# Last chunk of a decoder layer: order of the routing work, output matrices and expert tables

### What does this kernel compute?

```python
x = layernorm(x + self_attention(x))           # 16 heads, position bias from a filter table
x = layernorm(x + cross_attention(x, ctx))     # 77 context rows per sequence
x = layernorm(x + ffn(x))
...
# ffn: 8 experts of width 512, the best 2 of each token, low-rank parts (rank 16) beside W1, W3 and W2
scores = softmax(xf @ Wg.T); top-2, weights normalised to sum 1
h1 = xf @ W1[e].T + (xf @ A1[e].T) @ B1[e].T + b1[e]      # h3 likewise
y_e = g @ W2[e].T + (g @ A2[e].T) @ B2[e].T + b2[e]       # g = silu(h1) * h3
y = sum over e of gates[t, e] * y_e
```

### What does the change do?

Three things are changed around the last chunk.

- Before, the chunk ahead of the last had its gates turned after the first two turns of the last chunk's outputs, and its experts were chosen between the last chunk's divisions. Now the gates are turned ahead of the last group of outputs, and the experts are chosen ahead of all four divisions.
- W2 is loaded plain by the SyncE queue, and TensorE adds it in: two products of W2 with the identity matrix start the sum in PSUM to which the low-rank products are added. ScalarE's copy then writes the whole sum back. The accumulating transfers on GpSimd's queue are gone. Before, all eight low-rank steps stood ahead of the last chunk's turn; now one stands ahead of the turn, one ahead of the ranks, and six behind the ranks.
- The tables are made by tile on the partitions (one row per tile, 8 experts wide), and a product with a matrix of ones spreads them over the partitions. Before, every partition worked on all 71 tiles and 7 experts. The expert of each tile is released ahead of the row numbers, and the third tile's weights wait for the first gather.

```diff
+def tabulate(nc, release, step, spread, known, ident, ro, ps, scratch):
 
     space = CrossSpace(scratch)
-    passed, part = space.take(P, NT, E_ - 1), space.take(P, NT, E_ - 1)
-    sums = [space.take(P, NT) for _ in range(4)]
-    second, valid = sums[1], sums[2]
+    begun, hot, part, picked = space.take(P, E_), space.take(P, E_), space.take(P, TABLES, E_), space.take(P, TABLES)
+    diagonal = space.take(NT, TABLES, NT)
+    row, second, valid = (space.take(P, NT) for _ in range(3))
     counts, both, count_i, tiles = ro["counts"], ro["both"], ro["count_i"], ro["tiles"]
-    jumps, gaps, number, dummy = ro["jumps"], ro["gaps"], ro["number"], ro["dummy"]
+    jumps, lane = ro["jumps"], ro["tokens"][:, 0:1]
     release(nc.vector.tensor_copy(counts[:, :, :].rearrange("p n e -> p (n e)"), ps[:, TT * RANKS:TT * RANKS + RANKS]))
+    nc.vector.tensor_scalar(jumps[:, 3, :], counts[:, 0, :], -1.0, float(T), ALU.mult, ALU.add)
     step(nc.vector.tensor_tensor(both[:, :], counts[:, 0, :], counts[:, 1, :], ALU.add))
     step(nc.vector.tensor_scalar(count_i[:, 0, :], both[:, :], float(P - 1), None, ALU.add))
     step(nc.vector.tensor_scalar(count_i[:, 1, :], count_i[:, 0, :], 7, None, ALU.arith_shift_right))
...
         a, b = b, ro["ends"][1 if b is ro["ends"][0] else 0]
     ends, begin = a, b
     step(nc.vector.tensor_tensor(begin[:, :], ends[:, :], tiles[:, :], ALU.subtract))
...
-    step(nc.vector.tensor_tensor(gaps[:, :, :], jumps[:, :, 1:E_], jumps[:, :, 0:E_ - 1], ALU.subtract))
-    step(nc.vector.tensor_tensor(passed, ro["slots"][:, :].unsqueeze(2).to_broadcast([P, NT, E_ - 1]),
-                                 ends[:, 0:E_ - 1].unsqueeze(1).to_broadcast([P, NT, E_ - 1]), ALU.is_ge))
-    step(nc.vector.tensor_reduce(sums[0], passed, AXX, ALU.add))
-    step(nc.vector.tensor_copy(ro["tile_expert"][:, :], sums[0][0:1, :]))
-    for n in range(4):
-        step(nc.vector.tensor_tensor(part, passed, gaps[:, n, :].unsqueeze(1).to_broadcast([P, NT, E_ - 1]), ALU.mult))
-        step(nc.vector.tensor_reduce(sums[n], part, AXX, ALU.add))
-    step(nc.vector.tensor_tensor(second, number[:, :], sums[1], ALU.subtract))
-    step(nc.vector.tensor_scalar(second, second, jumps[:, 1, 0:1], None, ALU.is_ge))
-    step(nc.vector.tensor_tensor(valid, number[:, :], sums[2], ALU.subtract))
-    step(nc.vector.tensor_scalar(valid, valid, jumps[:, 2, 0:1], None, ALU.is_lt))
...
-    step(nc.vector.tensor_copy(ro["row_of"][:, :], sums[0]))
+    nc.vector.tensor_scalar(begun, begin[:, :], lane, None, ALU.is_le)
+    nc.vector.scalar_tensor_tensor(out=jumps[:, 0, :], in0=begin[:, :], scalar=-float(P), in1=ro["region"][:, 0:E_],
+                                   op0=ALU.mult, op1=ALU.add)
+    nc.vector.scalar_tensor_tensor(out=jumps[:, 1, :], in0=begin[:, :], scalar=float(P), in1=counts[:, 0, :],
+                                   op0=ALU.mult, op1=ALU.add)
+    step(nc.vector.scalar_tensor_tensor(out=jumps[:, 2, :], in0=begin[:, :], scalar=float(P), in1=both[:, :],
+                                        op0=ALU.mult, op1=ALU.add))
+    step(nc.vector.scalar_tensor_tensor(out=hot, in0=ends[:, :], scalar=lane, in1=begun, op0=ALU.is_gt, op1=ALU.mult))
+    step(nc.vector.tensor_tensor(part, jumps[:, :, :], hot.unsqueeze(1).to_broadcast([P, TABLES, E_]), ALU.mult))
+    step(nc.vector.tensor_reduce(picked, part, AXX, ALU.add))
+    step(nc.vector.tensor_tensor(picked[:, 0:3], picked[:, 0:3], ro["slots"][:, :], ALU.add))
+    table = spread(nc.vector.tensor_tensor(diagonal, picked[0:NT, :].unsqueeze(2).to_broadcast([NT, TABLES, NT]),
+                                           ident[0:NT, 0:NT].unsqueeze(1).to_broadcast([NT, TABLES, NT]), ALU.mult))
+    known(nc.vector.tensor_copy(ro["tile_expert"][:, :], table[0:1, 4, :]))
+    nc.vector.tensor_scalar(valid, table[:, 2, :], lane, None, ALU.is_gt)
+    step(nc.vector.tensor_scalar(second, table[:, 1, :], lane, None, ALU.is_le))
+    step(nc.vector.tensor_tensor(row, second, table[:, 3, :], ALU.mult))
+    step(nc.vector.tensor_tensor(row, row, table[:, 0, :], ALU.add))
+    step(nc.vector.tensor_tensor(row, row, valid, ALU.mult))
+    step(nc.vector.tensor_tensor(row, row, ro["dummy"][:, :], ALU.add))
+    step(nc.vector.tensor_copy(ro["row_of"][:, :], row))
     nc.vector.tensor_scalar(ro["sign"][:, :], second, 2.0, -1.0, ALU.mult, ALU.add)
     step(nc.vector.tensor_scalar(ro["offset"][:, :], second, -1.0, 1.0, ALU.mult, ALU.add))
...
+def diagonal_of(scratch):
+
+    space = CrossSpace(scratch)
+    space.take(P, E_), space.take(P, E_), space.take(P, TABLES, E_), space.take(P, TABLES)
+    return space.take(NT, TABLES * NT)
+
+
+def table_of(ps):
+
+    return ps[:, P:P + TABLES * NT].rearrange("p (n s) -> p n s", n=TABLES)
...
-            for c in range(4, NCH):
-                keep_x2(c)
+            def load_w2(n):
+                q, i, _ = w2_pairs()[2 * n]
+                e = 4 * q + 2 * i
+                sp.wait_ge(att_filled, ATT * (NCH - 1) + (HG - 2, HG - 1, HG, ATT)[n])
+                if n == 2:
+                    sp.wait_ge(f2_loaded, 32)
+                elif n == 3:
+                    sp.wait_ge(ro["w2_loaded"], 16)
+                sp.dma_start(w2[:, e:e + 2, :, :], io["w2T"][e:e + 2].rearrange("e (k p) c -> p e k c", p=P)
+                             ).then_inc((f2_loaded, ro["w2_loaded"])[n % 2], 16)
+
+            keep_x2(4)
+            keep_x2(5)
+            load_w2(0)
+            keep_x2(6)
+            for n in range(1, 4):
+                load_w2(n)
+            keep_x2(NCH - 1)
...
-                if u == 0:
-                    pe.wait_ge(f2_loaded, 16)
                 if u < 2:
                     pe.wait_ge(exp_done, LOW // 2 + PAIRS * NCH - 1 + u)
                 else:
                     pe.wait_ge(late_copied, u - 1)
+                if u // 2 % 2 == 0:
+                    pe.wait_ge(f2_loaded, 16 * (u // 4 + 2))
+                else:
+                    pe.wait_ge(ro["w2_loaded"], 16 * (u // 4 + 1))
+                for r in range(2):
+                    nc.tensor.matmul(ps_l[u % 2][:, r, :], ident[:, :], w2[:, 4 * q + 2 * i + r, 2 * m:2 * m + 2, :],
+                                     start=True, stop=False)
                 for mm in range(2):
                     for r in range(2):
                         rows = slice(32 * (2 * i + r), 32 * (2 * i + r) + 32)
                         a = (2 * m + mm) * P
                         last = nc.tensor.matmul(ps_l[u % 2][:, r, mm * D:(mm + 1) * D], f2[rows, q, a:a + P],
-                                                f2[rows, q, 2 * D:3 * D], start=True, stop=True)
+                                                f2[rows, q, 2 * D:3 * D], start=False, stop=(mm == 1))
...
-                    low_rank2(0)
+                    turn_gates(n - 1)
                 outputs(n, 3)
-                if n == NCH - 1:
-                    low_rank2(1)
-                elif n >= 1:
+                if 1 <= n < NCH - 1:
                     gate(n - 1)
                 if n + 1 < NCH:
                     turn_x1(n + 1)
                 turn_outputs(n, (0, 1))
-                if n >= 1:
+                if 1 <= n < NCH - 1:
                     turn_gates(n - 1)
                 if n + 1 < NCH:
                     queries(n + 1)
                     logits_of(n + 1, 0)
                     logits_of(n + 1, 1)
                 turn_outputs(n, (2, 3))
-            low_rank2(2)
             ranks(NCH - 2)
-            for u in range(3, 8):
-                low_rank2(u)
+            low_rank2(0)
             turn_x2(NCH - 1)
             gate(NCH - 1)
             turn_gates(NCH - 1)
...
             wait_bank(pe, "verdict", NCH, 0)
             nc.tensor.matmul(bank("verdict", NCH, 0)[:, 0:2], ones[:, :], good[:, :],
                              start=True, stop=True).then_inc(misc_filled, 1)
+            low_rank2(1)
             ranks(NCH - 1)
+            low_rank2(2)
+            pe.wait_ge(verdict, 2)
+            nc.tensor.matmul(bank("verdict", NCH, 0)[:, P:P + TABLES * NT], ones[0:NT, :], diagonal_of(scratch),
+                             start=True, stop=True).then_inc(misc_filled, 1)
+            for u in range(3, 8):
+                low_rank2(u)
...
-                if u % 2 == 0:
-                    act.wait_ge(att_filled, ATT * (NCH - 1) + (HG - 2, HG - 1, HG, ATT)[u // 2])
...
-            for u in range(3):
-                copy_w2(u)
             exp_gap(NCH - 2)
-            for u in range(3, 8):
-                copy_w2(u)
+            copy_w2(0)
             copy_x2(NCH - 1)
             exp_gap(NCH - 1)
+            for u in range(1, 8):
+                copy_w2(u)
...
-                tabulate(nc, release, step, ro, bank("rank", NCH - 1, 0), scratch)
+                def spread(instruction):
+                    instruction.then_inc(verdict, 1)
+                    dve.wait_ge(misc_filled, len(misc) + 1)
+                    return table_of(bank("verdict", NCH, 0))
+
```

(77 more changed lines are left out.)

### Where does the old version spend its time?

How to read it: one execution, slowest core, us unless ns; L and a number is a source line. 1 busy time by engine, 2 the same in 40 slices (tenths; PEclk the granted TensorE clock), 3 DMA queues, 4 the chain that set the end, 5 groups by cost and what they waited for, 6 DMA issues and landing times.

```text
span 1289.9 us, 28208 instructions
## 1 busy us (share of the span) xinstructions
PE 1180.4 (92%) x10751; PEld 682.3 (53%) x10751; DVE 860.3 (67%) x1473; ACT 794.2 (62%) x948; POOL 775.4 (60%) x516
## 2 busy tenths in 40 slices
PE   7999999999999999999899999439999999999980
PEld 3444233333333333332345453339999999999980
DVE  3454789999989999998557886724444444444445
ACT  4555799999999999999376657302222222222224
POOL 1233688878888788888246887734445444444433
PEclk9999899999999999999899999669999999999995
DMA  7699645485559553462277862977777777777748
GB/s 223 201 318 287 235 76 76 76 259 85 90 88 270 83 88 84 71 136 73 84 181 195 216 182 99 188 237 237 243 240 244 235 235 236 245 239 244 237 111 264
DMA packets 134222, 232.51 MB, mean 180 GB/s; under 512 B 31609, under 2 KB 80542, under 8 KB 133766
## 3 DMA queue, kind: packets, MB, share of 16 engines
q1 hardware_dynamic: 102432, 178.10, 46.9%
q0 software_dynamic: 25024, 39.74, 16.4%
q10 hardware_dynamic: 6630, 12.82, 3.4%
HBM read 103.91 MB, written 52.76 MB: 121 GB/s over the span
## 4 chain that ended last, share of the span: by engine, by line
PE 68%; DVE 13%; POOL 5%; issue 5%; ACT 4%; DMA 2%; SPq 0%; ACTq 0%; DVEq 0%; POOLq 0%
PE xp_ps_h L2421 20%; PE xp_ps_y L2433 9%; PE sa_sum L711 9%; PE sa_o L725 9%; DVE sa_probs L759 8%; PE sa_factor L711 4%; PE qp_ps L312 4%; POOL sorted L1136 2%; PE qp_ps L339 2%; ACT sa_probs L783 1%; PE cb_misc L1290 1%; PE cb_l L1305 1%; DVE sa_o_out L745 1%; PE xp_ps_x L2410 1%; ACT fi_rows L2547 1%
## 5 line engine op out<-in xcount | busy, mean ns | idle before, releaser
L807 POOL TENSOR_TENSOR sa_probs<-sa_probs,sa_factors 128x1024 f32<-128x1024 f32 x160 | 383.8, 2399 | 98.0 <-ACT sa_probs L777 98.0
L759 DVE TENSOR_TENSOR sa_probs<-sa_sum,sa_strips 128x1024 f32<-128x1024 f32 x352 | 413.0, 1217 | 44.0 <-PE sa_sum L711 43.7
L783 ACT ACTIVATE sa_probs<-sa_probs 128x1024 f32<-128x1024 f32 (+1 forms) x256 | 342.9, 1384 | 1.2 <-DVE sa_probs L759 1.2
L2421 PEld LDWEIGHTS xp_ps_h<-arena,big 128*128 128x128 f32 x2272 | 266.2, 193 | 5.1 <-ACT arena L2451 1.6
L2421 PE MATMUL xp_ps_h<-arena,big 128*128 128x128 f32 x2272 | 266.8, 276 | 0.9 <-ACT arena L2451 0.9
L725 PE MATMUL sa_o<-sa_probs,sa_v 128*17 128x512 f32 x2048 | 265.7, 594 | 0.8 <-POOL sa_probs L807 0.6
L2389 POOL DMA_INDIRECT y_sum<-stage,xp_place_of x71 | 114.4, 1612 | 190.7 <-DVE xp_weight_of L2480 89.2
L711 PE MATMUL sa_sum<-sa_qk 97*32 97x512 bf16 x2816 | 201.7, 383 | 12.0 <-DVE sa_probs L759 5.2
L711 PEld LDWEIGHTS sa_sum<-sa_qk 97*32 97x32 bf16 x2816 | 63.4, 95 | 230.2 <-DVE sa_probs L759 129.9
L777 ACT ACTIVATE sa_probs<-sa_factor 128x1024 f32<-128x1024 f32 x160 | 164.1, 1026 | 7.0 <-PE sa_factor L711 7.0
L2433 PE MATMUL xp_ps_y<-big,arena 128*128 x568 | 134.5, 380 | 1.3 <-DVE arena L2488 1.3
(11 more groups left out here) (249 smaller groups left out, 1284.9 us busy)
## 6 DMA issues: line engine op xcount, KB each, us to landing
big<-big SPq DMA_DIRECT2D x142, 512.0 KB
sa_strips<-line SPq DMA_DIRECT2D x3, 3840.0 KB, 16.5
sa_qk<-qstack SPq DMA_DIRECT2D x84, 128.0 KB
sa_qk<-kstack SPq DMA_DIRECT2D x84, 128.0 KB
oT<-sa_o_out SPq DMA_DIRECT2D x32, 256.0 KB, 2.4
kstack<-qp_parts SPq DMA_DIRECT2D x48, 128.0 KB, 3.8
qstack<-qp_parts SPq DMA_DIRECT2D x48, 128.0 KB
sa_factors<-factor_line SPq DMA_DIRECT2D x3, 1920.0 KB, 20.5
```

What stands on the lines that cost most here:

```text
L759: nc.vector.tensor_tensor(probs[s % RING][:, 2 * half:2 * half + 2, :], ps_sum[sums_before(s, half) % 2][:, :, :], strips[hg % 2][:, 2 * h ...
L783: nc.scalar.activation(probs[s % RING][:, 0:heads, :], probs[s % RING][:, 0:heads, :], ACT.Exp, scale=0.25).then_inc(exp_done, 1)
L807: nc.gpsimd.tensor_tensor(probs[s % RING][:, 2:4, :], probs[s % RING][:, 2:4, :], factors[hg % 2][:, :, c1 - CH:c1][:, :, ::-1], ALU.mult) ...
L2421: last = nc.tensor.matmul(ps_h[parity % 2][:, n, m * P:(m + 1) * P], w_now[s % WRING][:, n, k, m * P:(m + 1) * P], xT[parity % 2][:, k, :] ...
```

### What were the times without the change?

| What | Before |
|---|---|
| time, median of 3 runs (range) | 1292.52 us (1290.61 to 1292.66) |
| the profiled execution's own time | 1292.1 us |
| its span in the profile | 1289.9 us |
| TensorE busy, share of the span | 1180.4 us, 92% |
| VectorE busy, share | 860.3 us, 67% |
| GpSimd busy, share | 775.4 us, 60% |
| TensorE waits for the first gather, from 797 to 860 us | 29.0 us, once |
| granted TensorE clock, 802 to 822 / 822 to 845 / 845 to 860 us | 0.81 / 0.50 / 0.50 |
| one 128x512 float32 matmul of 128x128 weights (L1290, 8 in 3.63 us) | 0.45 us |

### Did it help?

New time over old: 0.9914, so faster.

The changed kernel takes 1281.4 us (median of 4 runs, 1279.85 to 1283.57) beside 1291.74 us of the kernel before (median of 4 runs, 1290.61 to 1292.66). The ratio is 0.9914 with a 95% interval of 0.989 to 0.9938: faster by 10.3 us, inside the range that was predicted (1277 to 1288). The profiled execution after took 1279.85 us with a span of 1278.0 us.

A forecast was written before the change was run, and what follows sets the result against it. Bound by a serial path through the last chunk (VectorE, norm, GpSimd's descriptors, scatter and gather), not TensorE. Terms of 7, 2 and 1 us sum to 10, kept as 9.5: 1283 us, 1277 to 1288 in 8 cases of 10.

The forecast's parts named there:

- Choice and divisions earlier by about 3.7 us: Last chunk: gates turned early put the choice into VectorE's idle time; moments about 3.7 us earlier, root near 813.7, not 817.38.
- GpSimd's queue ends about 7 us earlier, and so do scatter and gather: Last scatters, without W2's transfers ahead, start 8 us earlier; the queue ends about 7 us earlier, near 837 instead of 843.84.
- 2 us from scatter and gather landing faster: Last scatter's landing (6.60 us) and first gather's (6.21 us) together shorten by 2 us without accumulating transfers in the queue.
- 1 us from TensorE's higher clock: At the entry into the experts, TensorE runs at a higher clock, which saves 1 us.
- Six output steps in TensorE's former gap, about 2 us each at the high clock: Steps with identity products take about 2 us each, twice that at low clock; the last may end near the first gather.
- The shorter tables, done near 833 us, bind nothing: Behind the last chunk's places: the shorter tables should be done near 833 and hold up nothing.
- The strongest way to the other side (late steps at the low clock): Output steps, held by late W2 loads, end some 14 us after the gather could; 1297 us; slower by over 0.2%: 0.04.

### Why was the prediction right, and where its reasons were not?

The main cause of the 10.3 us is that the transfer engines no longer add W2 to the low-rank product. Four accumulating transfers of 1 MB each kept all 16 engines busy (share 1.17 for 30 us), and the scatters that the first expert tile waits for landed behind them. With everything else of the change in place but these additions, the kernel took 1294.89 us, no gain at all (ratio 1.0021, 1.0001 to 1.0041). With the same transfers writing plainly, at the same places of the same queue (the low-rank product is then lost), it took 1281.56 us. In the kernel before, plain writing alone gave 6.0 us (1285.11 beside 1291.12 us). The other 3.6 us up to 1281.56 us come with the early choice, the new tables and the later load of the third tile's weights, and only once the additions are gone.

In this part the "stretch" runs from a copy on VectorE, up to which both kernels have nearly the same code, to the first hidden product of the second expert tile. It was 63.07 us before and is 53.65 us after, 9.42 us less. The prediction summed 7 us (the queue of GpSimd), 2 us (faster landing) and 1 us (clock), and took off 0.5 us for the output steps. The same terms measured 5.9, 4.4 and 1.6 us, less 2.5 us. That the sum came so near is partly luck, as the errors of the terms cancel.

- **Choice and divisions earlier by about 3.7 us.** The mechanism was right, the size a little too large. The norm's root moved by 2.91 us, counted from the start of the stretch. With the early choice undone alone the root came 1.56 us later, the stretch was 2.6 us longer, and the kernel took 1283.33 us.
- **GpSimd's queue ends about 7 us earlier, and so do scatter and gather.** The size was near (5.9 us), and the reason given was the step that failed. The prediction put 7 of its 10 us on the place of the scatters in GpSimd's instruction stream and only 2 us on landing. With the additions kept, the last scatter was issued 4.4 us earlier than before and the gather still followed 4.5 us later than before, since the scatter needed 15.51 us to land. Issue was not the limit, the engines' time was.
- **2 us from scatter and gather landing faster.** This term was too small. From the last scatter's issue to the gather's issue it was 7.72 us before and is 6.56 us after, with the scatters 6 us earlier. The gather itself took 6.21 us before; after, the weights' copy that waits for it was issued 2.95 us after the gather (845.35 - 842.40). Together this is 4.4 us. Of it 2.5 us are lost again, as the experts now wait for the output steps: from the gather's issue to TensorE's first turn of an expert tile it was 6.45 us before and is 5.71 us after.
- **1 us from TensorE's higher clock.** From that first turn to the second tile's hidden products it was 7.17 us before and 5.56 us after, 1.6 us. The granted clock was 0.50 (1.2 GHz) from 822 us to 860 us before, while TensorE was idle but for short pieces; after, with the output steps running, it was 1.00 (2.4 GHz) from 835 us on.
- **Six output steps in TensorE's former gap, about 2 us each at the high clock.** Such a step sums identity and low-rank products for a part of W2; it took 2.98 us. The term of the identity products was mis-sized: one 512-wide float32 product shows as two instructions, so the 0.45 us that the table before gives for one was half a product, and two products take 1.91 us instead of 0.9. The prediction also left out that five of these steps stand behind the product that spreads the new tables. TensorE stands idle for 2.21 us until VectorE has that product's input ready, and the granted clock behind it is 0.50 (1.2 GHz) from 831 to 833 us. So the steps, and no longer the gather, release the experts. Taking away either cause lets the gather release them again: without the identity products of the last five steps (their W2 is then missing) TensorE entered the experts 1.9 us earlier, and with the old tables, all products kept, 2.8 us earlier. In both cases it then stood idle first, its first tile took 5.25 and 5.44 us instead of 3.84 us, and the stretch was only 0.37 and 1.33 us shorter (1280.69 and 1281.66 us).
- **The shorter tables, done near 833 us, bind nothing.** The row numbers were ready at 833 us, and with the old tables put back the kernel took 1281.66 us, the same within the noise. But the product that spreads the new tables does hold up the output steps, as said above.
- **The strongest way to the other side (late steps at the low clock) did not come.** The steps behind the tables' product ran from 831 to 847 us, only the first of them at the low clock.

The Trainium skill's page "DMA: Bandwidth & Descriptors" says in its section "Issuing engines are not separate DMA queues" that transfers run on the same 16 engines whatever engine issued them, and interleave there. The trace agrees: at a share of 1.17 an earlier place in GpSimd's stream did not help the scatter, which took 15.51 us to land. The same page's section "SWDGE vs HWDGE vs iDMA" says that accumulation is open only to transfers issued by GpSimd; it gives no price for it, and the price here is that of the runs.

What stays open: with the additions kept, early choice and new tables made the kernel no faster, if anything slightly slower than before. The new tables release the weights' copies at 833 us, into busy engines and ahead of the last scatters, where before they began at 845 us. That this is the reason is argued from the trace; no run changed it alone. Nor was the third tile's wait for the first gather undone alone. And no run parts the addition itself from the larger number of packets that it came with (5600 against 2528 in the queue).

### What carries over to other kernels?

Before a transfer's issue is moved up, look at whether the transfer engines have free time at all. Here, at a share of 1.17 and with 15.51 us from issue to landing, an issue 4.4 us earlier bought nothing. Price an accumulating transfer by its engine time and packets, not by its bytes, and try it once as a plain write; if the time falls, let TensorE add the two parts in PSUM, best in a gap where its work also keeps its clock up. Then look at what that work waits for: here a wait in the middle of it held up the entry too.

### What did the runs show of the hardware that was not expected?

- The queue that holds the four 1 MB transfers of W2 and the scatters took 5600 packets and 63.4% of the 16 engines' time over 63 us when W2 was added, and 2528 packets and 40.6% when it was written plainly, for the same 8.16 MB. The difference, 22.8% of 63 us, is 14.4 us of packet time on all engines, 3.6 us for each MB added if all of it belongs to the additions.
- An adding transfer landed in 13.1 us (median), a plain one in 7.2 us. The Trainium skill's page "DMA: Bandwidth & Descriptors" gives 6.15 us of engine time for 1 MB in its section "Bandwidth"; the fastest plain one that GpSimd issued here landed in 6.5 us, with other traffic beside it.
- GpSimd needed 1.58 us (median) to issue an adding transfer and 0.94 us for a plain one.
